# Seven unused dense products on TensorE between a recurrence and the far products of the second half

## What was changed

TensorE waits for the last reflection product, then makes seven products of the identity matrix with the matrix of block ones, read four times over as 512 columns. They go to bank 0 of the accumulators, where no one reads them.

```diff
@@ -1548,6 +1548,14 @@
                 for g in range(NPREP):
                     if n == prep_round(g):
                         preparation(g)
+            def stay_busy(n):
+
+                pe.wait_ge(s_X, 2 * NR)
+                for _ in range(n):
+                    pe.matmul(ps[:, 0, 0:512].rearrange("p (c k) -> p c k", k=128), ident[:, :],
+                              blockones[:, :].unsqueeze(1).broadcast_to([128, 4, 128]), start=True, stop=True)
+
+            stay_busy(7)
             for u in range(FIRST_FAR):
                 far(1, u)
 
```

## What the kernel has to compute

```python
w = w * rsqrt(sum(w * w, -1) + 1e-06)
L = tril(einsum('bshd,brhd->bhsr', w, w), -1) * beta
C = solve_triangular(L, tril(einsum('bshd,bjhd->bhsj', w, k), -1), lower=True, unit_diagonal=True)
G = tril(einsum('bthd,bshd->bhts', q, w) * beta)
S = einsum('bthd,bjhd->bhtj', q, k) - G @ C
logits = S * scale + Fc[..., :, None] - Fc[..., None, :]
P = softmax(where(mask, logits, -inf))
o = einsum('bhtj,bjhd->bthd', P, v) @ Wo
```

## Baseline

| | before |
|---|---|
| median of 3 runs | 718.64 us (717.85 to 722.75) |
| the profiled execution | 719.2 us |
| its span in the profile | 717.4 us |
| mean granted TensorE clock | 0.916 |
| TensorE matmuls busy | 619.8 us (86%), 8906 records |
| TensorE weight loads busy | 422.7 us (59%) |
| VectorE busy | 451.5 us (63%) |
| ScalarE busy | 296.4 us (41%) |
| GpSimd busy | 180.5 us (25%) |

### Its profile

How to read it: one execution, slowest core, us unless ns; L and a number is a source line. 1 busy time by engine, 2 the same in 40 slices (tenths; PEclk the granted TensorE clock), 3 DMA queues, 4 the chain that set the end, 5 groups by cost and what they waited for, 6 DMA issues and landing times.

```text
span 717.4 us, 20832 instructions
## 1 busy us (share of the span) xinstructions
PE 619.8 (86%) x8906; PEld 422.7 (59%) x8906; DVE 451.5 (63%) x827; ACT 296.4 (41%) x596; POOL 180.5 (25%) x325
## 2 busy tenths in 40 slices
PE   6879788786777687999999997988899999999994
PEld 2445345554665575666666675666665676676672
DVE  5596977999364747777777648999743322222244
ACT  3561044223344343444444444455534454445331
POOL 8121312324133443122222232233320000000043
PEclk9899987989567678999999999999989999999998
DMA  4000000000000957588787200000003222202101
GB/s 95 0 1 0 0 1 5 4 3 1 5 5 24 230 130 148 119 203 200 200 198 194 75 2 2 2 4 0 2 1 124 77 80 81 79 15 69 67 14 38
DMA packets 27801, 44.82 MB, mean 62 GB/s; under 512 B 12491, under 2 KB 21373, under 8 KB 27715
## 3 DMA queue, kind: packets, MB, share of 16 engines
q1 hardware_dynamic: 27715, 43.56, 23.9%
HBM read 41.66 MB, written 1.89 MB: 61 GB/s over the span
## 4 chain that ended last, share of the span: by engine, by line
PE 51%; DVE 28%; issue 9%; ACT 8%; POOL 2%; SPq 1%; DMA 0%; DVEq 0%; ACTq 0%; POOLq 0%
PE ps L1757 13%; PE ps L1744 11%; PE ps L1569 7%; DVE small L1202 4%; PE ps L1534 4%; ACT R L886 3%; PE ps L1616 2%; DVE R L1046 2%; PE ps L1484 2%; DVE R L1035 2%; DVE wb_rep L984 2%; DVE R L1050 2%; DVE R L1284 2%; PE ps L1644 1%; DVE small L1279 1%
## 5 line engine op out<-in xcount | busy, mean ns | idle before, releaser
L911 ACT ACTIVATE hid<-ps,b1e 128x448 f32<-128x448 f32 x128 | 75.9, 633 | 88.9 <-PE ps L1744 81.0
L1757 PE MATMUL ps<-hid,w2r 128*128 128x448 f32 x256 | 102.2, 542 | 0.8 <-DVE qx L1380 0.8
L1371 DVE TENSOR_TENSOR R<-ps,R 128x448 f32<-128x448 f32 x32 | 20.0, 625 | 107.2 <-PE ps L1757 100.2
L1757 PEld LDWEIGHTS ps<-hid,w2r 128*128 128x128 f32 x256 | 48.5, 191 | 40.2 <-issue 39.4
L1569 PE MATMUL ps<-R,qtr 32*56 32x384 f32 x1024 | 57.7, 511 | 6.0 <-ACT R L886 5.5
L1744 PE MATMUL ps<-xh,w1h 128*128 128x448 f32 x128 | 57.7, 451 | 0.0
L1113 DVE STREAM_TRANSPOSE R<-R 128x1536 f32<-128x1536 f32 x32 | 55.0, 1753 | 0.1
L1484 PE MATMUL ps<-R,blockones 128*128 128x512 f32 (+9 forms) x108 | 41.5, 504 | 7.5 <-DVE R L1035 7.5
L1744 PE MATMUL ps<-xh,w1l 128*128 128x448 f32 x128 | 47.6, 372 | 0.0
L1744 PE MATMUL ps<-xl,w1h 128*128 128x448 f32 x128 | 47.3, 370 | 0.0
L524 POOL TENSOR_TENSOR early<-R 128x112 f32<-128x112 f32 (+7 forms) x16 | 25.3, 1581 | 81.5 <-DVE R L1050 59.4
(11 more groups left out here) (281 smaller groups left out, 1312.8 us busy)
## 6 DMA issues: line engine op xcount, KB each, us to landing
R<-in_ctx SPq DMA_DIRECT2D x16, 1344.0 KB
R<-ewk SPq DMA_DIRECT2D x8, 896.0 KB, 5.1
qtr<-qkeep SPq DMA_DIRECT2D x64, 56.0 KB, 2.8
R<-in_ctx SPq DMA_DIRECT2D x16, 156.0 KB
w1r<-in_L_ffn_W SPq DMA_DIRECT2D x8, 256.0 KB, 5.2
w2r<-in_L_ffn_W SPq DMA_DIRECT2D x8, 256.0 KB, 2.8
res<-in_x SPq DMA_DIRECT2D x1, 896.0 KB, 6.2
qkeep<-qx SPq DMA_DIRECT2D x8, 112.0 KB, 2.1
```

The costliest lines, as they stand in the source:

```text
L911: nc.scalar.activation(hid[:, n % 2, f, :], ps[:, 1 + f, 0:CW], ACT.Relu, bias=b1e[:, e % 2, f:f + 1]).then_inc(m_relu, 1)
L1757: mm = pe.matmul(ps[:, out_bank(n), 0:CW], w2r[:, e % 2, f, :], hid[:, n % 2, f, :], start=(f == 0), stop=(f == FC - 1))
```

## On the chip

New time over old: 1.0083, so slower.

Over 20 runs of each, the changed kernel takes 723.64 us (median; 717.62 to 730.40) and the kernel before 718.25 us (711.63 to 722.75). The ratio is 1.0083, with a 95% interval from 1.0058 to 1.0109: 6.0 us slower, 4.2 to 7.8. Two runs of the changed kernel, of 729.02 and 730.40 us, count as slow and stand outside the ratio. Plain averages differ by less: 722.31 us over the other 18 runs and 718.42 us for the kernel before, so 3.9 us. The profiled execution of the changed kernel took 720.49 us (span 718.7), so it is one of its quicker ones.

What follows compares the result with a forecast made beforehand. The prediction took the chain of waits to follow TensorE from the second half's far products on. Delay of 3.1 us less 2.6 us regained through clock gave 0.5 us longer, 719.1 us, with a range of 713.5 to 723.5.

Steps and rivals of the forecast that it cites:

- The free time is 2.9 us: Before the second half's far products, TensorE waits 2.9 us for VectorE's query spread; seven products take about 6.0 us, 3.1 late.
- That delay is on the path: At the second half's far products, the chain of waits follows TensorE, so starting 3.1 us late lengthens the kernel.
- 2.6 us come back: Behind the products, a clock kept up lets short matmuls issue faster: 9.6% of 27.3 us, 2.6 us regained.
- a slow stretch of 27.3 us: Granted clock in the kernel before, read as one fall and one rise: at its lower level from 177.3 to 204.6 us.
- Each us late costs one us: At the far products' start, the 3.1 us of delay was counted in full, before subtracting 2.6 us regained.
- The strongest slower case: Just after the products the clock falls all the same, the 3.1 us are not paid back: 721.8 us; no separate chance.
- The faster case: Matmul durations follow the clock through the whole stretch and issue catches up behind the products: 714 us; no separate chance.

## Looking back

### Why the prediction was wrong

**The measured outcome has one main cause: the far products start late.** The seven products take 6.3 us where TensorE had 2.9 us free, and the first far product follows 6.26 us after the last reflection product instead of 2.94. With TensorE merely idle until about the same moment (6.43 us), and no product, the kernel took 1.0073 times as long (1.0041 to 1.0105), against 1.0083 (1.0058 to 1.0109) for the change. With three products, which fit into the free time, it was 0.9976 (0.9945 to 1.0007); with seven narrow ones of 32 columns, the same instructions without the delay, 1.0021 (0.9991 to 1.0051); with fourteen, 9.3 us late, 1.0118 (1.0083 to 1.0153).

The forecast was 719.1 us, 0.5 us longer: 3.1 us of delay less 2.6 us that come back. Point by point:

- *The free time is 2.9 us, the seven products take 6.0 us, and the far products start 3.1 us late.* This held: they start 3.3 us late, 0.2 more, as the products took 6.20 us from their start to the first far product.
- *That delay is on the path.* This held in kind: idle time alone, without any product, made the kernel 5.2 us longer (2.9 to 7.5).
- *2.6 us come back, because the products keep the clock up.* This is the step that failed. The clock was at full speed through the products and the first far products, and then at its lower level from 186 to 216 us, 30 us, where the forecast had read a slow stretch of 27.3 us before. The far stage, from the first far product to the last, became 0.7 us shorter in the profiled executions of the two kernels (51.07 to 50.41 us): TensorE's busy time fell by 1.9 us, and its waits on issue grew by 1.3. The forecast had scaled the rate of matmul records with the clock, from 329 in 10 us at 0.50 to 364 at full clock. The rate does not follow the clock so: in the changed kernel it was 377 in 10 us at 0.50. Where the clock was up, right behind the products, TensorE ran dry for longer: 2.33 and 2.26 us in place of 1.52 and 1.41 (1.7 to 2.3 in three more traces of the change), while the next instructions arrived 3.3 to 3.9 us apart at either clock. Idle time instead of products left the stage just as short (50.48 and 50.90 us, beside 50.3 to 51.3 in four traces of the change), so nothing of the return can be put down to the dense work. One of these traces with idle time had a clock of 0.58 in the stage and one with the products 0.73, and the stages took 50.90 and 50.84 us: the 4.8 us of busy time that the second saved, it waited.
- *Each us late costs one us.* The size was off. The delay of 3.3 us cost 6.0 us (4.2 to 7.8), 6.7 (4.1 to 9.3) when the change was measured again, and 5.2 (2.9 to 7.5) as idle time; the delay of 9.3 us cost 8.5 (6.0 to 11.0). The longer delay fits one for one; the shorter one, with the products, lies above it, and as idle time its interval allows either. How far above is uncertain: plain averages of the runs give 3.9 us in the first measurement and 6.3 in the second. No trace shows the excess: there, 3.3 us at the start are about 2 at the last far product and 1 where the second part begins. These traces, of the change and of idle time, are of executions of 717 to 722 us, while the medians of these kernels are 723 to 724. Among the runs of the change, the nine under 722 us had a granted clock of 0.925 over the whole span, the nine between 723 and 727 us one of 0.918; in which stage that lies was not caught. A lower mean clock does not explain the excess, as the change had 0.921 on average when measured again and the kernel before beside it 0.920. The cause of the excess stays open.
- *The strongest slower case: the clock falls just after the products, the delay is not paid back, 721.8 us.* In direction this is what happened, some 5 us after the products; the measured median is 723.64, just above the range that ended at 723.5. The ratio, 1.0083, lies within the 1% that the forecast held most likely.
- *The faster case: matmul durations follow the clock and issue catches up, 714 us.* The durations did (1.9 us less busy time in the far stage), issue did not (1.3 us more waits).

Of the 5.5 us between the 0.5 forecast and the 6.0 measured, 2.6 are the return that did not come, 0.2 the longer delay, and 2.7 the price of the delay above one for one.

### What to carry to other kernels

Filler products are free only as long as they end before the wait does. Take the wait's length from the timeline (2.9 us here, from the end of the last reflection product to the first far product), and divide it by the length of one product (0.86 us, since fourteen took 12.28 us and seven 6.28), which gives three and not seven. Before paying for a faster clock, look at what the stage behind it is made of: in one that is busy time plus waits on issue, as here, a shorter busy time can come back as longer waits. To tell what filler does from what its delay does, let the engine idle for the same time in its place.

### What the runs showed of the hardware that was not expected

Instructions did not run further ahead while TensorE waited. Counted from the wait for the last reflection product, TensorE ran dry after 168 matmul records in the kernel before (3.5 us idle), after 168 with the seven products (14 of theirs and 154 of the far products), and after 167 behind 7.0 us of idle time; the next instructions were fetched only once the far products had begun. With fourteen products it was otherwise: an instruction transfer started at 178.8 us, 5.1 us ahead of the first far product and while the fourteen still ran, and TensorE first ran dry after 295 records. In these traces the next transfer came with the instructions taken, and not with the time waited.

A clock that dense work had kept up did not last: at 0.99 from 180 to 186 us, with TensorE busy for 3.39 of 6.00 us and one break of 2.33 us between short matmuls, it stood at 0.50 from 186 to 216, though TensorE was busy for 23.82 of those 30.00 us.

Products of 32 columns are far dearer than their columns: seven of them took 1.75 us, and seven of 512 columns 6.28.
